# A chunked delta rule as a loop over tiles, with its DRAM arrays laid out in chunk order

## The diff under test

In stage one k, the masked q k^T and v go into one array `pk` in the order tile, chunk, sequence, row; k^T and q^T into `kqT` by tile and chunk; v is stored a second time, for the FIR stage, as before. Four semaphores count the stores. The fill of `scratch_xs` with zeros (9088 KB) moves from the start of stage one to stage two, on ScalarE's queue. The inverses are stored in chunk order. In stage three three loads bring one chunk of one group into one of four slots, TensorE's code is a loop of eight turns over a tile of four chunks, and k^T u' is one 32 x 128 by 32 x 128 product a sequence, over all pairs of heads; VectorE multiplies by a mask that keeps the blocks of the same head where it copied before. The state starts from zeroed buffers, and every product of a chunk is done for the first chunk too. In the diff, removed lines of stage three's engine code are left out.

```diff
@@ -182,30 +184,40 @@
             sp.sem_inc(x_in, PAIRS - 1)
 
             sp.wait_ge(consts, 1)
-            sp.dma_start(scr["xs"].rearrange("(p a) d -> p a d", p=P), zrow[:, :].unsqueeze(1).to_broadcast([P, NTL * TR // P, D])).then_inc(zst, 16)
             for b in range(BATCH):
                 sp.dma_start(scr["v"][b, 0:WIN, :], zrow[0:WIN, :]).then_inc(zst, 16)
             with sp.Fori(0, PAIRS) as i:
-                rows = lambda name, u: scr[name][bass.ds(2 * i + u, 1), :, :].rearrange("a p n -> (a p) n")
+                def chunks(u, n, src, done):
+                    for c in range(CPT):
+                        to = scr["pk"][:, c, bass.ds((2 * i + u) * CH, CH), n * D:(n + 1) * D].rearrange("t j x -> j t x")
+                        sp.dma_start(to, src[c * CH:(c + 1) * CH, :, :]).then_inc(done, 16)
+                def channels(u, n, done):
+                    to = scr["kqT"][:, :, :, n, bass.ds((2 * i + u) * CH, CH)].rearrange("t c d i -> d (t c) i")
+                    sp.dma_start(to, kq[u][:, n, :].rearrange("d (n i) -> d n i", i=CH)).then_inc(done, 16)
                 for u in range(2):
-                    sp.wait_ge(v_ready, nth(i, u, 0, 1))
-                    sp.dma_start(scr["v"][bass.ds(2 * i + u, 1), WIN:WIN + SEQ, :].rearrange("a (t p) d -> p (a t) d", p=P), vt[u][:, :, :]).then_inc(stored, 16)
+                    wait_apart(sp, v_ready, nth(i, u, 0, 1), sp_waits)
+                    sp.dma_start(scr["v"][bass.ds(2 * i + u, 1), WIN:WIN + SEQ, :].rearrange("a (t p) d -> p (a t) d", p=P), vt[u][:, :, :]).then_inc(v_stored, 16)
+                    chunks(u, 2, vt[u], v_stored)
                 for u in range(2):
-                    sp.wait_ge(tok_ready, nth(i, u, 0, 1))
-                    sp.dma_start(rows("k", u), flat(kt[u][:, :, :])).then_inc(stored, 16)
+                    wait_apart(sp, tok_ready, nth(i, u, 0, 1), sp_waits)
+                    chunks(u, 0, kt[u], k_stored)
                 for u in range(2):
-                    sp.wait_ge(act_ready, nth(i, u, 1, 3))
-                    sp.dma_start(rows("qT", u), kq[u][:, 1, :]).then_inc(stored, 16)
+                    wait_apart(sp, act_ready, nth(i, u, 1, 3), sp_waits)
+                    channels(u, 1, kq_stored)
                 for u in range(2):
-                    sp.wait_ge(back_ready, nth(i, u, 0, 1))
-                    sp.dma_start(rows("kT", u), kq[u][:, 0, :]).then_inc(stored, 16)
+                    wait_apart(sp, back_ready, nth(i, u, 0, 1), sp_waits)
+                    channels(u, 0, kq_stored)
                 for u in range(2):
-                    for name, src, ready in (("attnT", at, at_ready), ("A", am, am_ready)):
-                        sp.wait_ge(ready, nth(i, u, 0, 1) + (2 if ready is at_ready else 0))
-                        sp.dma_start(rows(name, u), src[u][:, :, :, :].rearrange("p t h c -> p (t h c)")).then_inc(stored, 16)
-            sp.wait_ge(stored, 16 * STORES * (PAIRS + 1))
-            sp.wait_ge(zst, 16 * (BATCH + 1))
+                    wait_apart(sp, am_ready, nth(i, u, 0, 1) + 2, sp_waits)
+                    sp.dma_start(scr["A"][bass.ds(2 * i + u, 1), :, :].rearrange("a p n -> (a p) n"), am[u][:, :, :, :].rearrange("p t h c -> p (t h c)")).then_inc(gram_stored, 16)
+                    wait_apart(sp, at_ready, nth(i, u, 0, 1) + 2, sp_waits)
+                    chunks(u, 1, at[u][:, :, :, :].rearrange("p t h c -> p t (h c)"), gram_stored)
+            for done, n in STORES:
+                sp.wait_ge(done, 16 * n * (PAIRS + 1))
+            sp.wait_ge(zst, 16 * BATCH)
 
         @block.gpsimd
         def _(pool):
...
@@ -300,13 +312,14 @@
                     wait_apart(dve, x_in, i + 2, dve_waits)
                     sums(i + 1)
 
-                dve.wait_ge(stored, (i + 1) * (16 * STORES))
+                dve.wait_ge(k_stored, (i + 1) * (16 * K_))
                 for u in range(2):
                     dve.wait_ge(rn_ready, nth(i, u, 0, 1))
                     dve.tensor_tensor(heads(kt[u][:, :, :]), per_head(A[u][:, 1, :]), over(rn[u][:, :], DH), ALU.mult).then_inc(tok_ready, 1)
                 if more:
                     norm(i + 1)
 
+                wait_apart(dve, gram_stored, (i + 1) * (16 * GRAM), dve_waits)
                 for u in range(2):
                     dve.wait_ge(gram_done, nth(i, u, 0, 1))
...
@@ -360,7 +375,7 @@
 
                 started(0)
 
-                act_e.wait_ge(stored, (i + 1) * (16 * STORES))
+                act_e.wait_ge(am_ready, nth(i, 1, 0, 1))
                 for u in range(2):
                     act_e.wait_ge(gates_done, nth(i, u, 0, 1))
                     act_e.activation(beta[u][:, :].rearrange("p (t h) -> p t h", t=TPS), A[u][:, 0, 0:96].rearrange("p (t g) -> p t g", t=TPS)[:, :, 20:24],
@@ -368,8 +383,10 @@
                 started(1)
                 activated(0, [kact[u][:, :] for u in range(2)])
                 started(2)
+                act_e.wait_ge(kq_stored, (i + 1) * (16 * KQ))
                 activated(1, [kq[u][:, 1, :] for u in range(2)])
                 activated(2, [vact[u][:, :] for u in range(2)])
+                act_e.wait_ge(v_stored, (i + 1) * (16 * V))
                 for u in range(2):
                     act_e.wait_ge(tok_done, nth(i, u, 1, 2))
                     act_e.activation(flat(vt[u][:, :, :]), A[u][:, 3, :], ACT.Copy).then_inc(v_ready, 1)
...
@@ -650,11 +670,20 @@
                 for t in range(n * NT // 8, (n + 1) * NT // 8):
                     act_e.activation(X[:, t, :], X[:, t, :], ACT.Identity, bias=res["minus_mean"][:, t:t + 1]).then_inc(centred, 1)
                 act_e.wait_ge(solved[e], k + 1)
-                act_e.dma_start(scr["T"][first[e] + k], um[e][k % 2][:, :, :].rearrange("p a b -> p (a b)")).then_inc(mats_out[e][k % 2], 16)
+                for b in range(GP):
+                    seq = (first[e] + k) * GP + b
+                    for c in range(CPT):
+                        p0 = b * 64 + c * 16
+                        to = scr["T"][seq // 4, c, seq % 4 * CH:(seq % 4 + 1) * CH, :, :].rearrange("j t (h i) -> j (t h) i", h=H).rearrange("j x i -> x j i")
+                        act_e.dma_start(to, um[e][k % 2][p0:p0 + 16, :, :]).then_inc(mats_out[e][k % 2], 16)
+                if n == 3:
+                    act_e.wait_ge(zero_ready, 1)
+                    act_e.dma_start(scr["xs"].rearrange("(p a) d -> p a d", p=P), zrow[:, :].unsqueeze(1).to_broadcast([P, NTL * TR // P, D])).then_inc(filled, 16)
+            act_e.wait_ge(filled, 16)
             act_e.wait_ge(centred, NT)
             for e in ("pool", "dve"):
                 for m in range(2):
-                    act_e.wait_ge(mats_out[e][m], 16 * (SHARE // 2 + 1))
+                    act_e.wait_ge(mats_out[e][m], 16 * GP * CPT * (SHARE // 2 + 1))
 
         @block.tensor
...
@@ -674,54 +703,55 @@
 def delta_rule(nc, scr, res):
...
     with ExitStack() as ctx:
         sb, pb, sem = tensors(nc, ctx, "dr")
         GB = 4
         PAIR = 2
         TURNS = BATCH // (GB * PAIR)
-        LAST = CPS - 1
-        rings = lambda name, shape: [[sb(f"{name}{m}{g}", shape) for g in range(PAIR)] for m in range(2)]
+        TILES = TURNS * TPS
+        STEPS = TILES * CPT
         each = lambda name, shape: [sb(f"{name}{g}", shape) for g in range(PAIR)]
 
-        kT, qT = rings("kT", [D, GB, P]), rings("qT", [D, GB, P])
-        kk, vv, aT = (rings(n, [P, CPT, D]) for n in ("kk", "vv", "aT"))
-        tT = rings("tT", [P, CPT, TPS * H, CH])
-        oo = rings("oo", [P, CPT, D])
+        kq = each("kq", [D, CPT, 2, GB * CH])
+        rows = each("rows", [P, CPT, 3 * D])
+        tT = each("tT", [P, CPT, H * CH])
+        oo = [each(f"oo{m}", [P, CPT, D]) for m in range(2)]
         R, us = each("R", [P, D]), each("us", [P, D])
         S = each("S", [D, GB, D])
+        same_head = sb("same_head", [D, GB, H, DH])
         SP_ = pb("SP", [P, GB, 512])
         A = [pb(f"A{g}", [P, 512]) for g in range(PAIR)]
         O = [pb(f"O{g}", [P, CPT, D]) for g in range(PAIR)]
         per = lambda name: [sem(f"{name}{g}") for g in range(PAIR)]
-        zeroed, pe_waits = sem("zeroed"), sem("pe_waits")
-        ks_done, r_ready, ua_done, us_ready, sp_done, s_ready, o_done, o_ready = (
-            per(n) for n in ("ks_done", "r_ready", "ua_done", "us_ready", "sp_done", "s_ready", "o_done", "o_ready"))
-        t_loads, loads, stored = ([[sem(f"{n}{m}{g}") for g in range(PAIR)] for m in range(2)] for n in ("t_loads", "loads", "stored"))
+        zeroed, pe_waits, cleared, masks = sem("zeroed"), sem("pe_waits"), sem("cleared"), sem("masks")
+        ks_done, r_ready, ua_done, us_ready, sp_done, s_ready, used, o_ready = (
+            per(n) for n in ("ks_done", "r_ready", "ua_done", "us_ready", "sp_done", "s_ready", "used", "o_ready"))
+        loads = [[sem(f"loads{g}{c}") for c in range(CPT)] for g in range(PAIR)]
+        stored = [per(f"stored{m}") for m in range(2)]
```

(228 more changed lines are left out.)

42 lines of the change are left out of this document (14 added, 28 removed).

## The computation

```python
qc, kc, vc, kbc = (rs(q), rs(k), rs(v), rs(kb))          # chunks of 32 rows; kb = k * beta, v = v * beta
A = jnp.where(tri_strict, -(kbc @ jnp.swapaxes(kc, -1, -2)), 0.0)
T = solve_triangular(eye - A, eye, lower=True)
u = T @ vc
w = T @ kbc

def step(S, inp):
    q_i, k_i, u_i, w_i = inp
    attn = jnp.where(causal, q_i @ jnp.swapaxes(k_i, -1, -2), 0.0)
    u_adj = u_i - w_i @ S
    o_i = q_i @ S + attn @ u_adj
    return (S + jnp.swapaxes(k_i, -1, -2) @ u_adj, o_i)
```

## Where the time went without the edit

| | |
|---|---|
| median of 3 runs | 2045.81 us (2037.67 to 2045.87) |
| the profiled execution's own time | 2040.32 us |
| its span in the profile | 2038.6 us, 37233 instructions |
| TensorE matmuls, weight loads (busy) | 1058.0 us (52%), 820.0 us (40%) |
| VectorE, ScalarE, GpSimd (busy) | 1001.7, 678.3, 731.4 us |
| busiest DMA queue | 305140 packets, 183.78 MB, 33.7% of 16 engines |
| stage one: first and last product of rows by rows | 40.7 and 268.6 us |
| stage three: first load issued, first matmul | 575.81 and 593.32 us |
| stage three: matmuls in 700 to 750 us | 36.95 us busy, granted clock 0.54, DMA share 0.51 |

### Its profile

The page is one execution under the profiler, slowest core; times in us unless marked ns, Lnnn a source line. Parts: engine busy times, 40 slices in busy tenths (PEclk is TensorE's granted clock), DMA queues, the critical chain, the costliest instruction groups (busy, mean ns, idle before and its releaser), DMA issues. The chain is left out here.

```text
span 2038.6 us, 37233 instructions
## 1 busy us (share of the span) xinstructions
PE 1058.0 (52%) x13509; PEld 820.0 (40%) x13509; DVE 1001.7 (49%) x2499; ACT 678.3 (33%) x1772; POOL 731.4 (36%) x898
## 2 busy tenths in 40 slices
PE   5588820540007677378810005999990404514998
PEld 4366610530005455255500004899880202202676
DVE  5477739789912222377550000011111776776886
ACT  4366510340001111155500003555550202202998
POOL 4355548418500000243117771000006755732332
PEclk8678755895555655565655557999995657757999
DMA  8422399693055553332002224777761101100001
GB/s 237 152 94 107 124 138 187 130 204 57 21 115 125 136 132 85 107 109 89 35 26 73 70 72 150 215 220 227 212 186 49 31 21 31 34 8 11 22 27 37
DMA packets 332724, 209.26 MB, mean 103 GB/s; under 512 B 143010, under 2 KB 299812, under 8 KB 332452
## 3 DMA queue, kind: packets, MB, share of 16 engines
q1 hardware_dynamic: 305140, 183.78, 33.7%
q0 software_dynamic: 8192, 16.79, 2.9%
q10 hardware_dynamic: 19248, 6.79, 1.9%
HBM read 132.97 MB, written 74.32 MB: 102 GB/s over the span
## 5 line engine op out<-in xcount | busy, mean ns | idle before, releaser
L1424 DVE TENSOR_TENSOR ex_ys<-ex_yp,ex_pack 128x256 f32<-128x256 f32 x71 | 30.1, 425 | 433.3 <-PE ex_yp L1474 433.3
L1541 POOL DMA_INDIRECT gl_yk<-scratch_ys,gl_sl x128 | 128.3, 1002 | 40.6 <-issue 37.4
L1278 POOL DMA_INDIRECT scratch_xs<-rt_rows,rt_sl x128 | 123.2, 963 | 50.1 <-issue 36.0
L1433 ACT ACTIVATE ex_xT<-ex_xp,ex_cols 128x256 f32<-128x256 f32 x71 | 40.1, 565 | 301.6 <-PE ex_xp L1457 301.6
L1474 PEld LDWEIGHTS ex_yp<-ex_pack,ex_hT 128*128 128x128 f32 x1136 | 137.8, 192 | 3.6
L1474 PE MATMUL ex_yp<-ex_pack,ex_hT 128*128 128x128 f32 x1136 | 138.1, 275 | 0.0
L1464 PE MATMUL ex_hp<-ex_xT,ex_pack 128*128 128x256 f32 x568 | 136.2, 383 | 0.0
L1457 PE MATMUL ex_xp<-ident,ex_xin 128*128 128x128 f32 x142 | 29.0, 287 | 203.3 <-DMA ex_xin<-scratch_xs 203.3
L1662 PE MATMUL gl_main<-ident,gl_h 128*128 128x128 f32 x64 | 17.6, 435 | 221.8 <-DVE gl_h L102 221.8
L1441 ACT ACTIVATE ex_hT<-ex_hp,ex_pack 128x256 f32<-128x256 f32 x284 | 119.3, 471 | 24.6 <-PE ex_hp L1464 22.9
L669 PE MATMUL fi_F<-fi_toep,fi_vst 128*128 128x192 f32 x256 | 51.3, 347 | 124.3 <-DVEq L608 92.9
(11 more groups left out here) (314 smaller groups left out, 3255.9 us busy)
## 6 DMA issues: line engine op xcount, KB each, us to landing
ex_pack<-in_pack SPq DMA_DIRECT2D x71, 578.0 KB, 3.8
fi_toep<-in_fir_pad SPq DMA_DIRECT2D x32, 384.0 KB, 3.6
scratch_xs<-di_zrow SPq DMA_DIRECT2D x1, 9088.0 KB, 33.8
ex_xin<-scratch_xs SPq DMA_DIRECT2D x71, 128.0 KB, 2.4
scratch_ys<-ex_ys SPq DMA_DIRECT2D x71, 128.0 KB, 2.2
fi_vwin<-scratch_v SPq DMA_DIRECT2D x16, 512.0 KB, 11.4
scratch_v<-di_vt SPq DMA_DIRECT2D x16, 256.0 KB, 2.4
scratch_k<-di_kt SPq DMA_DIRECT2D x16, 256.0 KB, 2.5
```

The lines of the kernel that those rows point to most:

```text
L1278: pool.indirect_dma_start(out=scr["xs"], out_offset=bass.IndirectOffsetOnAxis(ap=sl[u][:, k, t:t + 1], axis=0), in_=rows[u][:, t, :], in_o ...
L1424: dve.tensor_tensor(ys[i % 2][:, :, :], y_ps[i % 2][:, 0:SUB * D].rearrange("p (s d) -> p s d", s=SUB), b2_of(i).unsqueeze(1).to_broadcast ...
L1433: act_e.activation(xT[j % 2][:, :], x_ps[j % 2][:, 0:TR], ACT.Identity, bias=cols[:, 4:5], scale=cols[:, 3:4]).then_inc(xT_ready, 1)
L1541: pool.indirect_dma_start(out=yk[m][u][:, n, t, :], out_offset=None, in_=scr["ys"], in_offset=bass.IndirectOffsetOnAxis(ap=sl[m][u][:, n, ...
```

## Forecast, written ahead of the run

The delta rule was taken as bound by TensorE's instruction supply. Terms: 2045.8 - 78 (delta rule) - 20 (fill) + 10 (small packets) + 3 (inverses' stores) = 1961 us, range 1905 to 2020 us.

## Measured

Change in run time: -5.7%.

The kernel after takes 1926.57 us (median of 4 runs, 1922.42 to 1929.4) against 2043.22 us for the kernel before in the same comparison: a ratio of 0.9431, with a 95% interval of 0.9402 to 0.9459. The profiled execution has a span of 1924.8 us.

A forecast was written before the change was run, and what follows sets the result against it.

The forecast's parts named there:

- main mechanism: Delta rule (stage three): bound by TensorE's instruction supply, with stops of 0.7 to 2.7 us every 3.5 to 4.3 us.
- the new loop body should be fetched once: Delta rule: TensorE's looped code is fetched a single time, so a group-step falls from 3.5 us to 2.5 to 2.7 us.
- the single k^T u' product: Delta rule: 8 passes of 128 columns replace 32 small ones, about 0.15 us more.
- The size of a group-step: Delta rule: 2.5 to 2.7 us each in place of 3.5 us; 64 x 2.6 = 166 us.
- the tile ends: Delta rule: eight ends of tiles add some 10 us to the 166 us of group-steps.
- the 78 us forecast for it: Delta rule: its end moves from 836 to about 758 us, saving 78 us.
- The earlier start: Start of the delta rule: three loads per group at 0.5 us of issue let work start near 582 us.
- The fill of 9 MB: Stage one: it leaves the queue ahead of the first stores, ending ScalarE's single 19.7 us wait; 20 us gained.
- the small packets: Stage one: channel-major stores in 128-byte pieces make about 25 us of queue a pair; 10 us given back.
- Stage two: The inverses' scattered stores cost about 3 us at its end.
- The strongest way to the other side: Small writes make stage one DMA-bound (+160 us), loop body refetched each turn: about 2160 us; chance of slower 0.06.

## Review

### Why the prediction was right in its time, and which terms were off

The prediction was 1961 us, with a range of 1905 to 2020 us; the kernel took 1926.6 us. The direction and the main mechanism held, three terms were off.

**The main cause.** TensorE no longer waits for its own instructions in the delta rule. Before, its code for that stage was written out, 13952 matmuls and weight loads, and the engine stopped 48 times, mostly every 3.5 to 5 us and for 0.25 to 3.0 us, 56.1 us in all. The change makes it a loop whose body of 1408 is fetched once: the stops come to 7.7 us, the instruction queue moves 38 packets in place of 87, and the stage takes 160.7 us in place of 262.6. With the turns written out again and all else as in the new kernel, the time was 1984.7 us, 58 us more, with 77 packets, 32.6 us of stops and a stage of 216.6 us. So about 25 us of the 56 us in that stage are the stops themselves, and the rest comes with the lower granted clock, 0.68 against 0.87.

**The step "the new loop body should be fetched once" held, but it had no condition, and it has one.** Nothing in the prediction checked the body's length, so that it was short enough was luck. The prediction counted the single k^T u' product as 0.15 us of extra work a group-step. In fact it is what lets the loop work: it cuts the body from 1792 matmuls and weight loads to 1408. With the small products put back in the loop the kernel took 1997.0 us, with a stage of 225.5 us, and fetched its body anew every second turn; with a loop of two tiles a turn, the same instructions in the same order, 1995.7 us. With the small products and one head's products with attn left out, 1664 in the body, it took 1932.9 us and the stage 163.8 us. So the two parts of the change are not a sum. Stage three takes, in us:

| | small products | one wide product |
|---|---|---|
| written out | 247.6 | 216.6 |
| in a loop | 225.5 | 160.7 |

Without the loop the wide product gives 31 us, without the wide product the loop gives 22 us, together they give 87 us. The Trainium skill, Advanced Engine Details and Errata, section ISA Cache, has 128 KB on TensorE in lines of 256 instructions. The queue agrees on the line: 39 packets fewer than with the turns written out, for seven turns that are not fetched again, are 1426 instructions a turn at 256 a packet, and the body has 1408 matmuls and weight loads beside its waits. By that section's size 2048 instructions would fit; here a body of 1792, beside its waits and the counting of the loop, was already fetched again every second turn, so the measurement decides: a body with 1664 was kept, one with 1792 was not. How many waits and counting instructions stand in the body was not counted, and where the body starts within a packet was not varied, so the limit may lie elsewhere for another kernel.

**The size of a group-step, 2.5 to 2.7 us, was the term that missed most.** It came from rows at the 1.2 GHz level, and at that level the forecast was good: one group-step of the new kernel, from 601.43 to 604.19 us, is 2.76 us. Then the granted clock is at the 2.4 GHz level most of the time (0.87 over the stage, 0.55 before) and the group-step is 1.98 us. The level can be read from 8 passes of the k S product: 0.43 us from 579.04 us on, 0.65 us again at 588.38 us, behind stops of 1.30 and 2.25 us at 581.69 and 586.17 us, and 0.43 us from 605.03 us on, when the first turn with its stops was over. Of the six turns from 614.17 us on five have a granted clock of 1.00 and take 16.7 to 17.2 us each; the fifth turn has 0.82 and takes 18.9 us without a stop of the kind "issue" over 0.33 us, so the stops are not all that moves the clock. 64 group-steps took 149 us from the first to the last product, 2.33 us each, where 2.6 us and the tile ends had been forecast at 176 us: 27 us, about the 24 us by which stage three beat the 78 us forecast for it. The prediction took the clock of before as given, though the rows before had shown it low in a stage full of stops. The Trainium skill, TensorE: Matmul & The Clock Gate, section Loop structure matters more than you think, has it that whether matmuls stay warm is determined by the loop nest. The runs agree in this: with the same matmuls in the same order, the stage had a granted clock of 0.87 in a loop of one tile a turn and 0.67 in a loop of two, though what TensorE waited for was its own code.

**The earlier start.** TensorE's first product was forecast 6 us after the stage's first load and came 3.7 us after it. The prediction put the whole earlier start at 25 us; with TensorE's work in its old form and only the new loads, the second group started 28.8 us sooner and the stage was 15 us shorter than before.

**Stage one: two sizes were off and nearly cancelled.** The fill of 9 MB had been put at 20 us, from a wait of 19.7 us that the prediction gave to ScalarE. In the trace of before that was VectorE's wait for ScalarE, the second row here; ScalarE's own waits, for the stores of the turn before, are the first (us in total, times, longest):

```profile
ACT L366 <- DMA scratch_A<-di_am: 29.3, 6, 21.8
...
DVE logits L292 <- ACT di_beta L366: 19.7, 1, 19.7
```

With the fill back in stage one ScalarE waits once for 22.0 us, stage one is 23.3 us longer, and the kernel took 1955.3 us, 29 us more by the medians. So 20 us was nearly right for the wait and 3 to 9 us short for the time. The other waits for stores, 7.5 us of the 29.3, had been put at nothing; the stores counted apart took them away, which fits the further 5.4 us by which TensorE's last product began sooner. Against these 10 us had been expected from the small packets, 25 us of queue time a pair. The packets did not bind: the DMA share of the stage rose only from 0.44 to 0.57, and TensorE's last product began 28.8 us sooner in all. By the rows, what was given back is the end of the stage; no run tested this by itself. SyncE issues the stores of the last pair one after another, and the four in small pieces take 1.3 us each to issue. Three rows of the end of its list in the new kernel (start us, length us, operation, count):

```profile
236.21 1.44 SPq L202 DMA_DIRECT2D scratch_v<-di_vt  x1
...
245.53 5.19 SPq L198 DMA_DIRECT2D scratch_kqT<-di_kq  x4
...
256.00 1.82 SPq L194 DMA_DIRECT2D scratch_pk<-di_at  x4
```

The last product starts at 239.8 us and the last of these stores is issued at 257.8 us; the stage ends 23.0 us after the last product's start, where it had ended 7.8 us after it. That is 15.2 us given back, and 13.6 us are left of 28.8.

**Stage two** was forecast 3 us longer and is 1.6 us longer.

In sum: of the terms forecast, 78 us for the delta rule became 101.9, 20 less 10 for stage one became 13.6, and a loss of 3 in stage two became 1.6; with the rest of the kernel unchanged at 1200.3 us (1200.2 before) that is the 113.8 us between the two profiles. The strongest way to the other side, small writes at twice the average cost and a loop body fetched anew each turn, did not come in this form; but its second half is real: the body of the new kernel is only 256 to 384 matmuls and weight loads under the length at which it sets in.

### What to carry to other kernels

A long stream of short matmuls can be bound by the fetch of its own code: look for stops marked "issue" at equal distances and count the packets of the instruction queue. A loop gives its full gain only if its body stays under a length, here between 1664 and 1792 matmuls and weight loads. Over it the loop brought little or did harm: 22 us of the stage less than the same code written out with a body of 1792, and 10 us more with one of 2816. Near the limit, 7% of the matmuls less took 27% off the stage. When such stops go, expect the clock to rise as well, and size the new step at both levels.

### What the runs showed of the hardware

- The jump back to the head of a loop whose code is no longer kept costs about 5 us (5.07, 4.91 and 5.14 us in the loop of two tiles, 5.26, 5.49 and 5.46 us in the loop with small products), where it costs 0.2 to 0.4 us when the code is kept, and the stops within straight code were 3.0 us at most. The loop of two tiles was 10 us slower in its stage than the same code written out (226.8 against 216.6 us).
- The body of 1792 was fetched again every second turn: the third, fifth and seventh turn take nine packets each, two of them in the stop of about 5 us ahead, and 29 to 30 us. The turns between take none up to the last, which has one, and have no stop after their start; the fourth works for about 19 us. Why it alternates was not tried, nor the exact length at which it starts.
- A masked multiply of 128x512 from PSUM took 0.69 us on VectorE, the same as the plain copy that it replaced, so the mask cost nothing.
- The product 32*128 by 32x128 in 8 passes took 0.81 us at the lower clock and 0.50 us at the higher; the 32 small passes that it replaced took 0.42 us at the lower.
